# Rows on all partitions by a line of DRAM and a broadcast read; steps written out; calls reordered

**Profile.** The page is one execution under the profiler, slowest core; times in us unless marked ns, Lnnn a source line. Parts: engine busy times, 40 slices in busy tenths (PEclk is TensorE's granted clock), DMA queues, the critical chain, the costliest instruction groups (busy, mean ns, idle before and its releaser), DMA issues.

```text
span 1189.0 us, 21359 instructions
## 1 busy us (share of the span) xinstructions
PE 1129.4 (95%) x6576; PEld 978.3 (82%) x6576; DVE 994.7 (84%) x2747; ACT 596.7 (50%) x1162; POOL 328.9 (28%) x369
## 2 busy tenths in 40 slices
PE   3989999999999999999999999999999999999995
PEld 2878888888888888888888888888888888888784
DVE  4677898888889888888988888898888889888644
ACT  4344554545455454546545454654545465454432
POOL 2422423322242332224233222423322242331100
PEclk8989999999999999999999999999999999999998
DMA  5000001010100101010000101001110100100000
GB/s 199 11 27 18 19 19 36 28 43 18 35 35 18 35 31 40 18 37 34 18 35 34 37 18 40 30 18 35 35 35 18 43 27 18 37 34 19 1 37 35
DMA packets 20522, 38.74 MB, mean 33 GB/s; under 512 B 1424, under 2 KB 2064, under 8 KB 20496
## 3 DMA queue, kind: packets, MB, share of 16 engines
q1 hardware_dynamic: 20496, 38.41, 9.1%
HBM read 21.63 MB, written 16.78 MB: 32 GB/s over the span
## 4 chain that ended last, share of the span: by engine, by line
PE 67%; DVE 21%; issue 8%; ACT 2%; DMA 0%; DVEq 0%; SPq 0%; POOL 0%; POOLq 0%; ACTq 0%
PE bank L653 21%; PE bank L655 19%; PE bank L654 19%; DVE p_f L1047 6%; DVE ht_lo L979 3%; PE bank L659 3%; PE bank L710 2%; DVE z_lo L979 2%; DVE p_lo L979 2%; DVE bn L992 2%; PE bank L786 2%; DVE keep L1175 1%; DVE hab L1014 1%; DVE ha_lo L979 1%; PE bank L727 1%
## 5 line engine op out<-in xcount | busy, mean ns | idle before, releaser
L299 POOL TENSOR_TENSOR p_sum<-p_f 128x512 f32<-128x512 f32 x32 | 53.1, 1659 | 350.8 <-DVE p_f L1047 350.8
L653 PE MATMUL bank<-ht_hi,z_hi 128*128 128x256 f32 x512 | 144.8, 283 | 0.0
L654 PE MATMUL bank<-ht_lo,z_hi 128*128 128x256 f32 x512 | 144.8, 283 | 0.0
L655 PE MATMUL bank<-ht_hi,z_lo 128*128 128x256 f32 x512 | 144.7, 283 | 0.0
L1047 DVE TENSOR_SCALAR p_f<-v_row,col_b,col_a 128x512 f32<-128x512 f32 x128 | 111.8, 897 | 29.3 <-ACT v_row L362 24.0
L277 POOL TENSOR_TENSOR rstd<-var,minus_half 128x2 f32<-128x2 f32 x64 | 51.0, 797 | 292.6 <-DVE var L1006 292.6
L362 ACT ACTIVATE z_hi<-bank 128x512 fp32r<-128x512 f32 x128 | 76.3, 596 | 90.9 <-PE bank L655 90.9
L653 PE MATMUL bank<-p_hi,ha_hi 128*128 128x512 f32 x256 | 106.7, 417 | 2.7 <-DVE p_lo L979 1.1
L362 ACT ACTIVATE p_hi<-p_f 128x512 fp32r<-128x512 f32 x128 | 80.4, 630 | 43.9 <-DVE p_f L1047 43.8
L653 PE MATMUL bank<-wov_hi,ht_hi 128*128 128x512 f32 x256 | 101.8, 398 | 0.0
L655 PE MATMUL bank<-wov_hi,ht_lo 128*128 128x512 f32 x256 | 100.6, 393 | 0.0
(11 more groups left out here) (166 smaller groups left out, 3210.1 us busy)
## 6 DMA issues: line engine op xcount, KB each, us to landing
x_in<-x_dram SPq DMA_DIRECT2D x32, 512.0 KB, 3.4
out_dram<-keep SPq DMA_DIRECT2D x32, 512.0 KB, 2.8
keep<-w_v_dram SPq DMA_DIRECT2D x1, 1024.0 KB, 8.5
x<-w_o_t_dram SPq DMA_DIRECT2D x1, 1024.0 KB, 10.7
p_f<-w_lang_dram SPq DMA_DIRECT2D x1, 1024.0 KB, 12.8
keep<-w_grav_dram SPq DMA_DIRECT2D x1, 1024.0 KB, 5.4
h<-adj_ext_dram SPq DMA_DIRECT2D x1, 258.0 KB, 3.7
adjz<-adj_dram SPq DMA_DIRECT2D x1, 256.0 KB, 4.2
```

The source lines that it names most:

```text
L299: pool.tensor_tensor(p_sum[:], p_f[:, 0], p_f[:, 1], ALU.add).then_inc(s_part, 1)
L653: pe.matmul(o, a_hi, b_hi, start=first, stop=False)
L654: pe.matmul(o, a_hi, b_lo, start=False, stop=False)
L655: return pe.matmul(o, a_lo, b_hi, start=False, stop=last)
```

**Timings so far.**

| | value |
|---|---|
| median of three runs | 1191.03 us (1189.85 to 1192.1) |
| the profiled execution, its own time | 1190.7 us |
| its span in the trace | 1189.0 us |
| mean granted TensorE clock | 0.989 of full speed |
| ScalarE busy | 596.7 us (50%) |
| GpSimd busy | 328.9 us (28%) |
| VectorE busy, whole span | 994.7 us (84%) |
| TensorE matmul busy, whole span | 1129.4 us (95%) |
| TensorE idle in the largest single wait, in the first slices | 14.6 us |
| chain that ended last | TensorE 67%, VectorE 21%, issue 8% |

**Task.**

```python
h = jnp.maximum(_layernorm(x, axis=-1), 0.0)            # (b, c, n)
# layer 0: additive attention over n, then adj
q = jnp.einsum('c,bcn->bn', wq, h)
k = jnp.einsum('c,bcn->bn', wk, h)
scores = q[:, None, :] + k[:, :, None]
scores = jnp.where(scores > 0, scores, 0.01 * scores)
att = jax.nn.softmax(scores, axis=-1)
agg = jnp.einsum('bcn,bmn->bcm', h, att)
x = x + jax.nn.relu(jnp.einsum('oc,bcm->bom', adj, agg) + bm[None, :, None])
# layer 1: h (b, n=256, d=512), causal_mask = adj
h = jnp.maximum(_layernorm(x, axis=-1), 0.0)
z_l, z_g, v = h @ W_lang.T, h @ W_grav.T, h @ W_V.T
zn = z_l / jnp.maximum(jnp.linalg.norm(z_l, axis=-1, keepdims=True), EPS)
A_l = jnp.maximum(jnp.einsum('bnd,bmd->bnm', zn, zn), 0.0) * not_eye
d2 = jnp.maximum(sq + jnp.swapaxes(sq, -1, -2) - 2.0 * jnp.einsum('bnd,bmd->bnm', z_g, z_g), 0.0)
A_g = jnp.exp(-d2 / (2.0 * sigma * sigma)) * not_eye    # sq: row sums of z_g * z_g
K = w_l * _row_stochastic_causal(A_l, adj) + (1.0 - w_l) * _row_stochastic_causal(A_g, adj)
x = x + jnp.einsum('bnd,ed->bne', jnp.einsum('bnm,bmd->bnd', K, v), W_O)
```

**Change tried.** The three rows are made by two DMAs on SyncE's queue each: one writes the column of 128 x 4 values as a line of 512 values to DRAM, one reads the line back to all 128 partitions. The line lies in the order p * 4 + j, so layer 0 now works on n in that order: `h_make` and the matmuls of `total` read or write with a stride of four elements, and `mask_scaled` reads `rows` with a stride of four. `v_row` and `rz_row` get one buffer for each sample of a pair. The TensorE transpositions and ScalarE copies for the rows are gone, the loop of steps is written out, and the order of calls on all five engines is another. Of the orders, the first part of a step on TensorE and on VectorE is shown.

```diff
         hab = sb("hab", [128, 2, C])
         ha_hi, ha_lo = sb("ha_hi", [128, NB, C], fp32r), sb("ha_lo", [128, NB, C], fp32r)
-        v_row = sb("v_row", [128, N])
+        v_row = sb("v_row", [128, 2, N])
         p_f = sb("p_f", [128, NB, N])
         p_hi, p_lo = sb("p_hi", [128, NB, N], fp32r), sb("p_lo", [128, NB, N], fp32r)
         p_sum = sb("p_sum", [128, N])
-        rz_row = sb("rz_row", [128, N])
+        rz_row = sb("rz_row", [128, 2, N])

         x1 = sb("x1", [128, 2, CB, N])
...
             step(0, False, True, True)
-            with eng.Fori(1, PAIRS - 2) as i:
+            for i in range(1, PAIRS - 2):
                 step(i, True, True, True)
             step(PAIRS - 2, True, True, False)
...
+            def ahead_load(p, b):
+                sp.wait_ge(s_x1, 2 * p - 2 + b + 1)
+                load(p, b)
+
+
+            def v_out(p, b):
+                sp.wait_ge(s_cols, 2 * p + b + 1)
+                sp.dma_start(v_line[b].rearrange("(p j) -> p j", j=NB), col_v[:, b]).then_inc(s_vline[b], 16)
+
+            def v_back(p, b):
+                sp.wait_ge(s_vline[b], 16 * p + 16)
+                sp.wait_ge(s_pf, 8 * p)
+                sp.dma_start(v_row[:, b], v_line[b:b + 1].to_broadcast([128, N])).then_inc(s_vrow[b], 16)
+
+            def rz_out(p, b):
+                sp.wait_ge(s_zinv, 2 * p + b + 1)
+                sp.dma_start(rz_line[b].rearrange("(p j) -> p j", j=NB), z_inv[:, b]).then_inc(s_rzline[b], 16)
+
+            def rz_back(p, b):
+                sp.wait_ge(s_rzline[b], 16 * p + 16)
+                sp.wait_ge(s_y, 4 * p)
+                sp.dma_start(rz_row[:, b], rz_line[b:b + 1].to_broadcast([128, N])).then_inc(s_rz[b], 16)
+
+            def rn_out(i):
+                sp.wait_ge(s_rn, 2 * i + 2)
+                sp.wait_ge(s_rows, 16 * i)
+                sp.dma_start(rn_line[0].rearrange("(p j) -> p j", j=2 * CB), r_norm[:].rearrange("p b t -> p (b t)")).then_inc(s_rnline, 16)
+
+            def rn_back(i):
+                sp.wait_ge(s_rnline, 16 * i + 16)
+                sp.wait_ge(s_mrn, 2 * i)
+                sp.dma_start(rows[:], rn_line.to_broadcast([128, 2 * C])).then_inc(s_rows, 16)
+
             def start():
-                for b in range(2):
-
-                    sp.wait_ge(s_x1, b + 1)
-                    load(1, b)
+                v_out(0, 0)
+                v_back(0, 0)
+                rz_out(0, 0)
+                rz_back(0, 0)
+                ahead_load(1, 0)
+                v_out(0, 1)
+                v_back(0, 1)
+                rz_out(0, 1)
+                rz_back(0, 1)
+                ahead_load(1, 1)

             def step(i, late, l0, ahead):
                 p = i + 1
-                for b in range(2):
-                    if late:
-                        store(i - 1, b)
-                    if ahead:
-                        sp.wait_ge(s_x1, 2 * p + b + 1)
-                        load(p + 1, b)
+                if l0:
+                    v_out(p, 0)
+                    v_back(p, 0)
+                if late:
+                    store(i - 1, 0)
+                if l0:
+                    rz_out(p, 0)
+                    rz_back(p, 0)
+                if ahead:
+                    ahead_load(p + 1, 0)
+                if l0:
+                    v_out(p, 1)
+                    v_back(p, 1)
+                if late:
+                    store(i - 1, 1)
+                if l0:
+                    rz_out(p, 1)
+                    rz_back(p, 1)
+                rn_out(i)
+                if ahead:
+                    ahead_load(p + 1, 1)
+                rn_back(i)

             def finish():
...
             def mask_scaled(i, b):
-                pool.wait_ge(s_rows, i + 1)
-                for t in range(CB):
-                    last = pool.tensor_tensor(k_f[:, b, t], adjz[:, t], rows[:, b], ALU.mult)
+                pool.wait_ge(s_rows, 16 * i + 16)
+                for t in range(CB):
+                    last = pool.tensor_tensor(k_f[:, b, t].rearrange("q (u p) -> q u p", u=CB),
+                                              adjz[:, t].rearrange("q (u p) -> q u p", u=CB),
+                                              rows[:].rearrange("q (p b u) -> q b u p", b=2, u=CB)[:, b], ALU.mult)
                 last.then_inc(s_mrn, 1)

             def inverse_norm(i, b):
                 pool.wait_ge(s_sqlm, 2 * i + b + 1)
+                pool.wait_ge(s_rnline, 16 * i)
                 pool.tensor_tensor(r_norm[:, b], sq_lm[:, b], minus_half[:], ALU.pow).then_inc(s_rn, 1)

...
-                    last = act.activation(h[:, t], x_in[:, b, t], ACT.Relu, scale=rstd[:, b, t:t + 1],
-                                          bias=nmr[:, b, t:t + 1])
+                    last = act.activation(h[:, t].rearrange("q (j p) -> q p j", j=NB),
+                                          x_in[:, b, t].rearrange("q (p j) -> q p j", j=NB), ACT.Relu,
+                                          scale=rstd[:, b, t:t + 1], bias=nmr[:, b, t:t + 1])
...
-            def v_rows(p, b):
-                act.wait_ge(s_vt, 2 * p + b + 1)
-                act.wait_ge(s_pf, 8 * p + 4 * b)
-                copy(v_row[:], L0_BANK[1][:]).then_inc(s_vrow, 1)
-
...
-            def rz_rows(p, b):
-                act.wait_ge(s_rzt, 2 * p + b + 1)
-                act.wait_ge(s_y, 4 * p + 2 * b)
-                copy(rz_row[:], L0_BANK[1][:]).then_inc(s_rz, 1)

...
-            def row_copy(i):
-                act.wait_ge(s_bc, i + 1)
-                act.wait_ge(s_mrn, 2 * i)
-                copy(rows[:].rearrange("p b n -> p (b n)"), ROW_BANK[:]).then_inc(s_rows, 1)
-
...
-            def v_to_row(p, b):
-                pe.wait_ge(s_cols, 2 * p + b + 1)
-                for j in range(NB):
-                    mm = column_to_row(L0_BANK[1][:, j * 128:(j + 1) * 128], col_v[:, b, j:j + 1])
-                mm.then_inc(s_vt, 1)

...
-                    mm = pe.matmul(L0_BANK[0][:, 2 * j:2 * j + 2], p_sum[:, j * 128:(j + 1) * 128], ones[:],
+                    mm = pe.matmul(L0_BANK[0][:, 2 * j:2 * j + 2],
+                                   p_sum[:].rearrange("q (p j) -> q j p", j=NB)[:, j], ones[:],
                                    start=True, stop=True)
                 mm.then_inc(s_tt, 1)
-
-            def rz_to_row(p, b):
-                pe.wait_ge(s_zinv, 2 * p + b + 1)
-                pe.wait_ge(s_vrow, 2 * p + b + 1)
-                for j in range(NB):
-                    mm = column_to_row(L0_BANK[1][:, j * 128:(j + 1) * 128], z_inv[:, b, j:j + 1])
-                mm.then_inc(s_rzt, 1)

...
+                    pe.wait_ge(*((s_vlo, 4 * i), (s_zlo, 8 * i), (s_dist, 2 * i - 1), (s_dist, 2 * i))[f])
...
-            def rows_of(i):
-                pe.wait_ge(s_rn, 2 * i + 2)
-                pe.wait_ge(s_zlo, 8 * i + 8)
-                for b in range(2):
-                    for t in range(CB):
-                        mm = column_to_row(ROW_BANK[:, b * C + t * 128:b * C + (t + 1) * 128], r_norm[:, b, t:t + 1])
-                mm.then_inc(s_bc, 1)

...
             def step(i, late, l0, ahead):
                 p = i + 1
+                if l0:
+                    adj_h(p, 0, 0)
+                if late:
+                    other_grav(i - 1, 0)
+                if l0:
+                    adj_h(p, 0, 1)
                 h2_transpose(i, 0, late)
-                if late:
-                    other_grav(i - 1, 0)
-                if l0:
-                    adj_h(p, 0, 0)
                 if late:
                     other_grav(i - 1, 1)
                 h2_transpose(i, 1, late)
                 h2_transpose(i, 2, late)
-                if l0:
-                    adj_h(p, 0, 1)
                 h2_transpose(i, 3, late)
                 if l0:
                     adj_h(p, 0, 2)
                     adj_h(p, 0, 3)
                 z_lang(i, 0)
+                if l0:
+                    q_row(p, 0)
                 z_lang(i, 1)
-                if l0:
-                    q_row(p, 0)
+                v_block(i, 0)
+                if late:
+                    k_transpose(i - 1, 0)
                 z_lang(i, 2)
-                if late:
-                    k_transpose(i - 1, 0)
-                if l0:
-                    v_to_row(p, 0)
-                v_block(i, 0)
+                z_lang(i, 3)
                 if late:
                     mix(i - 1, 0, 4 * i + 4, l0)
-                z_lang(i, 3)
                 v_block(i, 1)
-                if l0:
+                v_block(i, 2)
+                if l0:
+                    total(p, 0)
                     attend(i, p, 0, 0, late)
-                    total(p, 0)
+                    adj_h(p, 1, 0)
+                    adj_h(p, 1, 1)
                     attend(i, p, 0, 1, late)
-                    rz_to_row(p, 0)
-                    adj_h(p, 1, 0)
-                v_block(i, 2)
-                if l0:
-                    adj_h(p, 1, 1)
+                    adj_h(p, 1, 2)
```

(140 more changed lines are left out.)

206 lines of the change are left out of this document (85 added, 121 removed).

**Effect.** Change in run time: -0.44%.

| | before | after |
|---|---|---|
| median | 1191.57 us (1189.85 to 1192.84, 6 runs) | 1186.4 us (1184.68 to 1187.45, 6 runs) |
| ratio to before | 1 | 0.9956, 95% interval 0.9944 to 0.9969 |
| span of the profiled execution | 1189.0 us | 1182.6 us |
| TensorE matmul busy, instructions | 1129.4 us, 6576 | 1123.1 us, 6256 |
| VectorE busy | 994.7 us | 949.6 us |

The kernel got faster by 5 us, where 28 had been forecast: a gain of 0.4%, small but outside the interval of the noise. 320 transpositions are gone from TensorE, yet its busy time fell by 6 us only.

A forecast was written before the change was run, and what follows sets the result against it. The prediction took TensorE to bound the steps, with VectorE not far behind. Its sum was 1191 - 35 (transpositions) + 11 (round trips) - 4 (loop edges) = 1163 us, range 1143 to 1192 us.

The forecast's parts named there:

- The bound: Middle steps: TensorE, busy 5.00 of 5 us, sets the pace; VectorE is not far behind at 4.86 and 4.96.
- The gain of 35 us: TensorE in the steps: 80 groups of four transpositions leave, 0.44 us each, 35 us, nearly all on the pacing engine.
- The step that failed: TensorE's matmuls: they, the high and low parts and their number were said to stay the same; no cost counted.
- The round trip: Two DMAs in sequence per row: 5 to 6 us, mostly hidden; about 0.7 us lost in each of 16 steps, 11 us.
- The strongest way to a slower time: Softmax rows: round trips of 8 us or more, VectorE stands 2 to 3 us at each, TensorE waits; 1204 us; slower 0.15.
- The loop's edges: Loop of steps: writing the steps out should give back a few us at its edges, counted as 4 us.

**Why the prediction had the direction right and the size wrong.**

The main cause first: the change made the kernel faster by 5 us (0.9956 of before) and not by 28, because it also made 256 weight loads of the column sums read p_sum with a stride of 16 bytes, and each then takes 329 ns where it took 192. One group of sums went from 0.79 to 1.63 us on the engine that bounds the steps, 32 x 0.84 = 27 us. With the weights read at a stride of 8 bytes and all else of the change kept, the kernel took 1147.9 us; with unstrided weights, and GpSimd's last addition writing the order that they need, 1145.6 us; with the strided weights alone put into the kernel before, 1222.3 us in place of 1192.4.

Point by point:

- **The bound.** The prediction said that TensorE bounds the steps, close ahead of VectorE. This held: TensorE is busy 5.00 of 5 us in the middle of a step before and after, and in the kernel before, 27 us more on it came out as 30 us of time.
- **The gain of 35 us** for 80 groups of transpositions of 0.44 us held in size: 320 instructions left TensorE, and with unstrided weights its busy time is 1093.9 us, 35.5 below the 1129.4 of before. The time fell by more, 46 us, since TensorE's idle time fell too (from 59.6 to 50.6 us). It takes rows and order together: with the rows still made by transpositions, but the calls in the new order, the kernel took 1199.1 us.
- **The step that failed** was the sentence that the matmuls stay the same. Their number did. But the sums' operand got another access pattern, and the diff showed it; I priced every new instruction and no changed operand. The term was put at 0 and measures 27 us directly, 38.5 us with what follows from it (1186.4 against 1147.9 us). Weights with a stride of two elements, 8 bytes, loaded in 196 ns: not any stride costs, the one of 16 bytes does. The Trainium skill's page "SBUF — State Buffer", section "Door 1: The DMA port swizzle (why `[64,N]` ≈ `[32,N]`)", states 16-byte lines of SBUF and full bandwidth where consecutive accesses hit a line at least twice. With two float32 elements of each line used (196 ns) and with one (329 ns), this trace agrees; where the same note puts the stride that is free at 4 float32 elements, it doesn't: that is the stride of the 329 ns.
- **The round trip** was put at 5 to 6 us and took 1.4 + 4.1 us. Its cost in time was put at 11 us. With the rows read early from elsewhere the kernel took 1181.9 us in place of 1186.4, so all waiting for rows is worth some 4.5 us. Between the maximum of the softmax (q_max) and the first use of the row (p_f), VectorE has 6.6 us of its own time in the new order, as the prediction had counted.
- **The strongest way to a slower time**, VectorE standing at each row, is real but for the order: with the rows by DMA (and the stride moved to GpSimd's additions), the old order of calls took 1306.1 us, the new one 1163.0. In the old order TensorE waited 88 us for VectorE's late results, and the granted clock was 0.93. The prediction gave 1204 us for this way, with round trips of 8 us or more; they took 5.5. It counted 3 us of TensorE's waiting for each step, and the two places where VectorE's delays reach TensorE came to some 6 us (88 us in 15 steps); and it left out the clock, with which TensorE's busy time grew by 61 us for the same instructions (1163.8 against 1103.2 us).
- **The loop's edges**, 4 us: written out alone, the kernel before took 1191.9 us against 1192.4. Nothing.

That the direction was right is narrow luck: a gain of some 45 us (1192.4 to 1147.9 us) and a price of some 39 us (1147.9 to 1186.4 us) nearly cancel, and the prediction had only the first of them. With the 27 us put in, its sum would be 1190 us, close to the 1186.4 measured, but the other terms don't each fit: it let TensorE's waits grow by 11 us less 4, while its idle time is the same before and after (59.6 and 59.5 us), 9 us shorter without the stride and 9 us longer with it.

These 9 us, and the 27 us of the loads themselves, nearly make up the price. They show as TensorE's waits that the profile puts down to issue: 10.9 us in all after the change (0.70 us at the start of a middle step, until VectorE's low part of h ends), and 1.7 us with the weights at a stride of 8 bytes. Why the stride leads to these waits was not tried apart.

**What to carry to other kernels.**

When a diff reorders data, price the access pattern of every operand that it touches on the bounding engine, not only the instructions that it adds and drops: here a stride of 16 bytes in the weights of small matmuls cost 27 us directly and 38.5 us in all, and one strided write on GpSimd, which has the time, took its place for nothing (1186.4 to 1145.6 us). A row can be broadcast through DRAM in place of TensorE, at 5.5 us of latency, if the engine that waits has that much other work ahead of it in its order: the order of calls was worth 143 us here (1306.1 against 1163.0, both with the rows by DMA). Without the latency to cover, the same order gained nothing (1199.1 us against 1191.9).

**What the runs showed of the hardware.**

- A float32 weight load of 128 columns took 192 ns from neighbouring elements, 196 ns with a stride of 8 bytes and 329 ns with 16 bytes.
- GpSimd's addition of 128x512 float32 elements took 2.37 us with both reads at a stride of 16 bytes and 1.51 us without (1.57 times), but 1.58 against 1.45 us with one strided read of the two (1.09 times). With neighbouring elements read and a write in jumps of 512 bytes it took 1.30 us. The Trainium skill's "GPSIMD Engine Reference", section "7. Performance pitfalls for Q7 kernels", puts reads with a step over 8 bytes at about half as much again per element; with both reads strided this trace comes near to that, with one of two it doesn't.
- VectorE's reciprocal of 128x512 out of PSUM took 3.36 us, about five times a subtraction of that shape (0.68 us).
- A DMA that writes 512 single elements of 4 bytes to DRAM landed after 8.1 us, one with 128 runs of 16 bytes after 1.4 us.
- ScalarE's activation of 128x512 took 1.30 us with the strided write and 1.31 us with the strided read, 0.81 us without a stride.
